# Gathering full tiles of sorted edges into a ring of 64 slots, read by items of tile and window

### What does this kernel compute?

```python
h = relu(layernorm(x))
proj = einsum('ni,rio->rno', h, weight)            # 8 relations in layer one, 16 in layer two
m = (proj[etype, src] + bias) * edge_weight        # one row of 64 an edge
x = x + segment_sum(m, dst) + h @ loop_weight      # layer one
...
m = proj[etype16, src] * edge_weight
x = x + relu(segment_sum(m, dst))                  # layer two
...
# layers three (sums over neighbours with degrees) and four (typed attention, softmax by dst) follow
```

### What was edited?

The gathers, the weights and the scaling go by the 806 full tiles of the sorted edges, into a ring of 64 slots. The one-hot tiles and the sums go by 832 items, each a tile and a window whose edges lie in it; a tile that spans two windows is two items, which read the same slot, found by a register. Records are loaded twice in layer one: tiles by one transfer a group, items by 16 into a small buffer. The records are written to HBM before the counts by window, and the first tiles' rows are loaded between the stores of the table. Step 50 (the steps count from 0 to 51) has 6 gathers, step 51 none. In layer four, edges outside an item's window are marked on both sides.

```diff
+        def load_rows(sp, g):
+
+            sp.dma_start(recs[:, bass.ds(g.n * G, G), :], records[bass.ds(g.n * (G * P), G * P), :].rearrange("(j p) r -> p j r", p=P)).then_inc(s_rows[g.half], 16)
...
+                if lay is L[0] and w == 16:
+                    sp.wait_ge(s_sorted, 1)
+                    for h in range(2):
+                        load_rows(sp, Group(0, h))
...
-                sp.dma_start(recs[:, bass.ds(g.n * G + k, 1), :].rearrange("p o r -> p (o r)"),
-                             records[bass.ds(starts[k], P), :]).then_inc(s_recs[g.half], 16)
+                sp.dma_start(item_recs[:, g.half * G + k, :], records[bass.ds(starts[k], P), :]).then_inc(s_recs[g.half], 16)
...
-            with pool.Fori(0, TURNS) as it:
-                for h in range(2):
-                    pool.wait_ge(lay.staged, it * 2 + (h + 1))
+            if k == 0:
+                pool.wait_ge(lay.summed, 1)
+            turns = EC // (RING // G * G)
+            with pool.Fori(0, turns) as it:
+                for q in range(RING // G):
+                    pool.wait_ge(lay.staged, it * (RING // G) + (q + 1))
                     pool.sem_inc(pool_held, 1)
-                    for j in range(G):
-                        pool.indirect_dma_start(ring[:, h, j, 0:D], None, table,
-                                                bass.IndirectOffsetOnAxis(stage_row[h][:, j:j + 1], 0)).then_inc(lay.gathered[h], 16)
+                    gather_group(pool, lay, table, q, G)
+            for n in range(turns * (RING // G), -(-EC // G)):
+                pool.wait_ge(lay.staged, n + 1)
+                gather_group(pool, lay, table, n % (RING // G), min(G, EC - n * G))
+
+        def gather_group(pool, lay, table, q, many):
+
+            for j in range(many):
+                at = (q * G + j) * DW
+                pool.indirect_dma_start(ring[:, at:at + D], None, table,
+                                        bass.IndirectOffsetOnAxis(stage_row[q % 2][:, j:j + 1], 0)).then_inc(lay.gathered[q % 2], 16)
...
+            pe.wait_ge(s_sizes, 1)
+
+            nc.tensor.matmul(sizes_at(0, 1), falls[:, :], ones[:, 0:1], start=False, stop=False, skip_group_check=True).then_inc(s_tiles, 1)
...
+                if w == WPB * (ACC_BANKS - 1):
+                    pe.wait_ge(s_falls, 1)
+                if w == NW - 1:
+                    pe.wait_ge(s_sizes, 2)
+                    nc.tensor.matmul(sizes_at(1, NB), totals[:, 0:NB], ones[:, 0:1], start=False, stop=False, skip_group_check=True).then_inc(s_tiles, 1)
...
+                    _, slots = nc.values_load_multi_w_load_instructions(
+                        slot_off[0:1, bass.ds(at, G)], engines=[pe.engine], min_val=0, max_val=(RING - 1) * DW,
+                        skip_runtime_bounds_check_because="slots are below RING")
...
-                        last = nc.tensor.matmul(acc[:, bass.ds(offs_[j], DW)], hot[h][:, j, :], ring[:, h, j, :],
+                        last = nc.tensor.matmul(acc[:, bass.ds(offs_[j], DW)], hot[h][:, j, :], ring[:, bass.ds(slots[j], DW)],
...
-            rows = (row8, row16)[k]
-
-            def stage(g):
+
+            def stage(g, rows=True):
 
                 ts = bass.ds(g.n * G, G)
                 dve.wait_ge(lay.summed, g.n)
                 dve.sem_inc(dve_held, 1)
                 if k == 0:
+                    if rows:
+                        dve.wait_ge(s_rows[g.half], (g.turn + 1) * 16)
+                        dve.sem_inc(dve_held, 1)
+                        stage_rows(g, k)
                     dve.wait_ge(s_recs[g.half], (g.turn + 1) * (16 * G))
                     dve.sem_inc(dve_held, 1)
-                    nc.vector.tensor_copy(row8[:, ts], recs[:, ts, 0])
-                    nc.vector.tensor_copy(row16[:, ts], recs[:, ts, 1])
-                    nc.vector.tensor_copy(weight[:, ts], recs[:, ts, 2].bitcast(F32))
-                    nc.vector.scalar_tensor_tensor(local[:, ts], winrow[:, ts], -float(P), recs[:, ts, 3], ALU.mult, ALU.add).then_inc(s_unpacked, 1)
+                    new = item_recs[:, g.half * G:(g.half + 1) * G, :]
+                    nc.vector.tensor_copy(row8[:, ts], new[:, :, 0])
+                    nc.vector.tensor_copy(row16[:, ts], new[:, :, 1])
+                    nc.vector.scalar_tensor_tensor(local[:, ts], winrow[:, ts], -float(P), new[:, :, 3], ALU.mult, ALU.add).then_inc(s_unpacked, 1)
                     dve.wait_ge(s_unpacked, g.n + 1)
                     dve.sem_inc(dve_held, 1)
-                nc.vector.tensor_copy(stage_row[g.half][:, 0:G], rows[:, ts]).then_inc(lay.staged, 1)
-
-            def step(g, left=1):
+                elif rows:
+                    stage_rows(g, k)
+
+            def slots(g):
+
+                half_ring = g.turn % 2 if isinstance(g.turn, int) else g.turn & 1
+                return ring[:, bass.ds(half_ring * (2 * G * DW) + g.half * (G * DW), G * DW)].rearrange("p (g c) -> p g c", c=DW)[:, :, 0:D]
...
-                        stage(g.next())
+                        stage(g.next(), many == G)
...
-                    nc.vector.tensor_copy(hot[g.half][:, few, :], hotb[g.half][:, few, :])
-                dve.wait_ge(lay.gathered[g.half], (g.turn + 1) * (16 * G))
+                    last = nc.vector.tensor_copy(hot[g.half][:, few, :], hotb[g.half][:, few, :])
+                if many == 0:
+                    last.then_inc(s_weighed, 1)
+                    return
+                dve.wait_ge(lay.gathered[g.half], g.turn * (16 * G) + 16 * many)
                 dve.sem_inc(dve_held, 1)
-                nc.vector.tensor_tensor(ring[:, g.half, :, 0:D], ring[:, g.half, :, 0:D], weight[:, ts].unsqueeze(2).broadcast_to([P, G, D]), ALU.mult).then_inc(s_weighed, 1)
-
-            stage(Group(0, 0))
-            nc.vector.memset(ring[:, :, :, D:DW], 1.0)
+                weight = recs[:, ts, 2].bitcast(F32)
+                nc.vector.tensor_tensor(slots(g), slots(g), weight.unsqueeze(2).broadcast_to([P, G, D]), ALU.mult).then_inc(s_weighed, 1)
+
+            stage(Group(0, 0), k == 1)
+            nc.vector.memset(ring.rearrange("p (s c) -> p s c", c=DW)[:, :, D:DW], 1.0)
             with dve.Fori(0, TURNS - 1) as it:
                 step(Group(it, 0))
                 step(Group(it, 1))
-            step(Group(TURNS - 1, 0))
-            step(Group(TURNS - 1, 1), left=0)
+            step(Group(TURNS - 1, 0), many=TAIL)
+            step(Group(TURNS - 1, 1), left=0, many=0)
             dve.wait_ge(lay.done, 1)
+
+        def stage_rows(g, k):
+
+            nc.vector.tensor_copy(stage_row[g.half][:, 0:G], recs[:, bass.ds(g.n * G, G), k]).then_inc(L[k].staged, 1)
...
-            sp.wait_ge(s_sorted, 1)
             for h in range(2):
                 load_group(sp, Group(0, h))
             with sp.Fori(1, TURNS) as it:
                 for h in range(2):
-                    sp.wait_ge(s_recs[h], it * (16 * G))
+                    sp.wait_ge(s_unpacked, it * 2 + (h - 1))
                     sp.sem_inc(sp_held, 1)
+                    load_rows(sp, Group(it, h))
...
-            after(nc.vector.tensor_scalar(win_i, raw_dst, 7, None, ALU.arith_shift_right))
-            after(nc.vector.tensor_copy(win, win_i))
+            dve.sem_inc(s_sizes, 1)
...
+            nc.vector.tensor_copy(falls_i[:, :], sizes_at(0, 1)).then_inc(s_falls, 1)
...
+            after(nc.vector.tensor_scalar(win_i, raw_dst, 7, None, ALU.arith_shift_right))
+            after(nc.vector.tensor_copy(win, win_i))
+
+            for w in range(NB):
+                if w >= 4:
+                    steps.wait(but=3)
+                steps.then(nc.vector.tensor_scalar((isb, cum, picked, pos)[w % 4], win, float(w), None, ALU.is_equal, ALU.add, accum_out=totals[:, w:w + 1]))
+            steps.wait()
+            dve.sem_inc(s_sizes, 1)
+            dve.wait_ge(s_rows[0], 16)
+            stage_rows(Group(0, 0), 0)
+            dve.wait_ge(s_tiles, 2)
+            after(nc.vector.tensor_copy(small[0:NB, 0:1], sizes_at(1, NB)))
+            dve.sem_inc(s_sizes, 1)
+            dve.wait_ge(s_tiles, 3)
+
+            first_at, end_at, first_tile, whole, up, tile_end = (small_i[0:NB, i:i + 1] for i in range(6))
+            nc.vector.tensor_copy(first_at, sizes_at(2, NB))
+            after(nc.vector.tensor_tensor(end_at, small[0:NB, 0:1], sizes_at(2, NB), ALU.add))
+            nc.vector.tensor_scalar(first_tile, first_at, 7, None, ALU.arith_shift_right)
+            nc.vector.tensor_scalar(whole, end_at, 7, None, ALU.arith_shift_right)
+            after(nc.vector.tensor_scalar(up, end_at, float(P - 1), None, ALU.add))
+            after(nc.vector.tensor_scalar(tile_end, up, 7, None, ALU.arith_shift_right))
+            after(nc.vector.tensor_tensor(small[0:NB, 1:2], tile_end, first_tile, ALU.subtract))
...
+            after(nc.vector.tensor_scalar(slot_off, start_i[:, :], 7, RING - 1, ALU.arith_shift_right, ALU.bitwise_and))
```

(94 more changed lines are left out.)

### What did one profiled run look like?

The page is one execution under the profiler, slowest core; times in us unless marked ns, Lnnn a source line. Parts: engine busy times, 40 slices in busy tenths (PEclk is TensorE's granted clock), DMA queues, the critical chain, the costliest instruction groups (busy, mean ns, idle before and its releaser), DMA issues.

```text
span 3819.9 us, 92254 instructions
## 1 busy us (share of the span) xinstructions
PE 3037.8 (80%) x31706; PEld 2785.4 (73%) x31710; DVE 2357.0 (62%) x4455; ACT 525.2 (14%) x1865; POOL 2532.3 (66%) x2528
## 2 busy tenths in 40 slices
PE   5888888888886777888787786786888888888875
PEld 3788887888875677888787776454777777777765
DVE  8777777777775677777777676344444444444444
ACT  2111112211112112211111211110000000000000
POOL 1777777777772777777777775005777777777761
PEclk8888989999888889888889887797555555555555
DMA  4322223111115211111111113843222222222230
GB/s 127 47 45 46 47 46 64 43 42 43 43 43 134 62 41 46 45 41 41 41 41 42 49 41 59 340 168 127 71 78 71 76 72 77 71 77 71 78 52 23
DMA packets 248188, 264.51 MB, mean 69 GB/s; under 512 B 176784, under 2 KB 177680, under 8 KB 247872
## 3 DMA queue, kind: packets, MB, share of 16 engines
q0 software_dynamic: 80688, 112.24, 14.9%
q1 hardware_dynamic: 155414, 109.43, 9.4%
q10 hardware_dynamic: 12026, 42.13, 2.8%
HBM read 185.79 MB, written 77.77 MB: 69 GB/s over the span
## 4 chain that ended last, share of the span: by engine, by line
POOL 57%; issue 23%; PE 8%; SPq 4%; DVE 3%; DMA 3%; ACT 1%; POOLq 0%; DVEq 0%; ACTq 0%
POOL kvT L585 35%; POOL scratch L1402 21%; SPq L429 3%; PE acc L731 1%; PE work L692 1%; PE acc L1142 1%; PE acc L701 1%; DMA scratch<-counts 1%; DMA table<-evac 1%; DMA kvT<-table,stage_row 1%; PE work L1160 1%; SPq L425 0%; PE work L628 0%; PE acc L1351 0%; POOL split_sums L1407 0%
## 5 line engine op out<-in xcount | busy, mean ns | idle before, releaser
L585 POOL DMA_INDIRECT kvT<-table,stage_row x1664 | 1678.1, 1008 | 624.9 <-issue 528.8
L692 PE MATMUL work<-scratch 128*128 128x128 bf16 x20800 | 1338.1, 230 | 253.0 <-ACT work L523 155.5
L692 PEld LDWEIGHTS work<-scratch 128*128 128x128 bf16 x20800 | 1298.6, 104 | 291.3 <-issue 290.9
L969 DVE TENSOR_SCALAR scratch<-iotas,stage_f 128x1664 bf16<-128x1664 f16 x1664 | 1039.4, 685 | 222.3 <-PE work L692 215.4
L1402 POOL DMA_INDIRECT scratch<-table,stage_row x832 | 834.6, 1003 | 510.6 <-issue 266.7
L701 PE MATMUL acc<-kvT,scratch 128*128 128x65 f32 x3328 | 506.0, 323 | 159.8 <-DVE kvT L976 136.9
L701 PEld LDWEIGHTS acc<-kvT,scratch 128*128 128x128 f32 x3328 | 490.3, 238 | 177.2 <-issue 177.2
L1351 PE MATMUL acc<-kvT,scratch 128*128 128x68 f32 x1664 | 368.7, 423 | 69.2 <-issue 69.2
L1351 PEld LDWEIGHTS acc<-kvT,scratch 128*128 128x128 f32 x1664 | 358.8, 332 | 78.8 <-issue 78.8
L1308 PE MATMUL work<-q_parts,scratch 128*128 x2496 | 323.2, 232 | 77.5 <-issue 72.8
L1308 PEld LDWEIGHTS work<-q_parts,scratch 128*128 128x128 bf16 x2496 | 259.5, 104 | 149.7 <-issue 93.3
(11 more groups left out here) (261 smaller groups left out, 1341.3 us busy)
## 6 DMA issues: line engine op xcount, KB each, us to landing
kvT<-table,stage_row POOLq DMA_INDIRECT x1664
scratch<-locals_t SPq DMA_DIRECT2D x52, 512.0 KB, 3.8
counts<-digits ACTq DMA_DIRECT2D x25, 832.0 KB
scratch<-counts SPq DMA_DIRECT2D x25, 832.0 KB, 7.7
counts<-digits ACTq DMA_DIRECT2D x25, 768.0 KB
scratch<-counts SPq DMA_DIRECT2D x25, 768.0 KB, 8.9
recs<-records SPq DMA_DIRECT2D x832, 2.0 KB
table<-evac SPq DMA_DIRECT2D x26, 512.0 KB, 2.8
```

The source lines that it names most:

```text
L585: pool.indirect_dma_start(ring[:, h, j, 0:D], None, table, bass.IndirectOffsetOnAxis(stage_row[h][:, j:j + 1], 0)).then_inc(lay.gathered[h ...
L692: last = nc.tensor.matmul(bank(s // 4)[:, s % 4 * P:(s % 4 + 1) * P], wide[(h * G + j) % WIDE][:, s * P:(s + 1) * P], hotb[h][:, j, :], st ...
L969: last = nc.vector.tensor_scalar(wide[(g.half * G + j) % WIDE], iotas[:, :], stage_f[g.half][:, 0, j:j + 1], None, ALU.is_equal)
```

### How fast was the old version?

| | |
|---|---|
| median of 3 runs | 3824.76 us (3823.7 to 3825.08) |
| profiled execution | 3821.74 us, span 3819.9 us |
| TensorE busy | 3037.8 us (80%) |
| VectorE busy | 2357.0 us (62%) |
| GpSimd busy | 2532.3 us (66%) |
| chain that ended last, GpSimd at the gathers of layers one and two | 35% |
| chain that ended last, issue | 23% |
| gathers of layer one, first start to last start | 82.26 to 1177.25 us |

### Did it help?

Change in run time: +4.5%.

The kernel takes 4000.92 us (median of 5 runs, 3974.38 to 4011.06) against 3824.76 us before: 1.0454 times as long, 95% interval 1.0429 to 1.0479. It is 4.5% slower, and outside the range given. The profiled execution has a span of 3972.5 us, 152.6 us longer than before.

A forecast was written before the change was run, and what follows sets the result against it. The prediction took GpSimd's gathers to bound layers one and two, with the added TensorE work hidden under slack: 3824.8 - 13.5 (ends) - 11.5 (start) = 3800 us, range 3783 to 3826 us.

The forecast's parts named there:

- GpSimd sets the pace by its gathers: Layers one and two: 832 gathers a layer, started back to back, 1.32 us each, 21 us a group of 16.
- 3.5 us of slack: Layers one and two: a step of VectorE and TensorE takes some 3.5 us less than a group of gathers.
- The 1.75 us a wait: Issue ahead of TensorE's accumulation: 177.2 us in 101 waits before; as much again was to fit unseen in each step.
- The way to the other side: Registers and dynamic reads lengthen TensorE's step past a gather group: 1 us in 104 steps, about 3904 us; slower: 0.12.
- The gain of about 25 us at the start and the ends: Layers one and two: about 13.5 us saved at their ends and 11.5 us by the earlier start.
- the 11.5 us at the start of layer one: Earlier records and staging: second gather group begins near 91 us instead of 103.3, so about 11.5 us arrive, not 20.
- the 6.26 us at its end: End of layer one: VectorE's 6.26 us wait for the last gather goes, as the last two steps run without gathers.
- fewer gathers would bring little: Removing 26 gathers a layer, 34 us of GpSimd each, saves about 13.5 us together, not 68, as 52 item groups remain.
- 7.21 us: End of layer two: VectorE's 7.21 us wait for the last gather goes, as the last two steps run without gathers.

### Why was the prediction wrong?

**The main cause.** TensorE loads 16 slot registers, 1.10 us, right before each of 104 accumulations, the sums of 16 scaled tiles. The old kernel with only this load and the reads through it took 3995.5 us against 3828.15 us on the same chip (1.0429); the changed kernel took 1.0454 of its own before, without the slot registers 3809.34 us (0.9946), and with the load moved to the start of the group, the reads unchanged, 3840.51 us (1.0041). The change is slow because of this load in this place: TensorE's idle time before the accumulations that no engine caused went from 22.8 to 175.4 us, and its matmuls ran at a lower clock behind the gaps.

**That GpSimd sets the pace by its gathers, so other engines have room.** Right for the kernel before: VectorE waited for gathers 302.5 us in all. Without slot registers that picture is back, with 291.0 us of such waits. It failed as a premise for a change that adds work elsewhere, because the room was small.

**That the registers fit under 3.5 us of slack.** The prediction charged the 16 registers a group at 1.75 us, took VectorE's 302.5 us in 87 waits as a slack of 3.5 us a step, and so put the cost at nothing. This is the step that failed. It had three faults:

- The slack was VectorE's. TensorE waited for the scaled tiles in 53 of 104 steps, 136.9 us in all, 1.3 us a step on average. In 48 others it reached the accumulation late and stood 0.48 us with the tiles ready: those steps had no room. The two lines of the view of waits before:

```profile
PE acc L701 <- DVE kvT L976: 136.9, 53, 8.4
...
PE acc L701 <- issue: 22.8, 48, 0.8
```

- The price was taken from the wrong row. The 1.75 us a wait was idle time of the weight loads, not the duration of a register load. The load had a row of its own in the trace of before, 1.11 us for 16 values, and ahead of the accumulation little hides it: the gap grew from 0.47 to 1.76 us (medians of those that no engine caused). The Trainium skill, "DMA: Bandwidth & Descriptors", section "Latency and other measured facts", gives a floor of about 600 ns for a `tensor_load`; this trace has 1.10 us for one of 16 values, and that counts.
- The clock was left out. In the last step of layer two, 1.29 us more gap made the step 3.45 us longer than without the slot registers (20.38 against 16.93 us), since the 224 matmuls of the step ran at a mean granted clock of 0.83 instead of 1.00. The Trainium skill, "TensorE: Matmul & The Clock Gate", section "What's actually happening", says that the array's clock follows how busy it has been and is halved when idle; the rows agree that it falls, here with gaps of 1.76 us between bursts: 0.73 in the accumulation behind such a gap, 1.00 in that behind 0.47 us.

With such steps the gathers no longer set the pace: VectorE's waits for them fell from 302.5 to 11.4 us. A step of layer one, from accumulation to accumulation, went from 21.2 to 23.1 us and of layer two from 21.5 to 22.6 us, 51 times each: 155 us, where the profiled span grew by 152.6 us. VectorE stages a group only after the sum two groups back, so TensorE's delay went on to VectorE (229.9 us of waits) and to GpSimd (150.2 us).

**The way to the other side.** It was named: registers and reads that lengthen TensorE's step past a group of gathers, 1 us in each of 104 steps, 3904 us. The mechanism was right and the size too small: the steps grew by 1.9 and 1.1 us, and the time was 4001 us. Of its two halves the registers are to blame for most of the loss: with the same reads at a register's address and the load moved to the start of the group the kernel took 3840.51 us, 1.0041 of before.

**The gain of about 25 us at the start and the ends.** The size came out near once the load is away, 18.8 us between the medians (3828.15 - 3809.34), but in good part by luck, for the trace without slot registers does not show it where it was counted. Of the 11.5 us at the start of layer one nothing arrived: the first accumulation began at 108.94 us, before at 106.38. Nor did the 6.26 us at its end: the last gather was issued 19 us earlier than before (1158.22 against 1177.25 us), yet the last accumulation began 5 us later (1191.86 against 1186.71), as the last two groups of items still had their full steps to go. That fewer gathers would bring little was right. Only in layer two did the loop, from first to last accumulation, get shorter by what was counted: 7.5 us (1089.8 against 1097.2), where 7.21 us were expected. The two profiled spans differ by 6.5 us (3819.9 and 3813.4); what makes up the rest of the 18.8 us stays open. In the changed kernel itself the second group of gathers began 8.3 us earlier, where 11.5 us were counted, since the first step began 5.5 us later (86.94 against 81.48 us).

**What stays open.** The other 31.2 us between the load moved early (3840.51 us) and no slot registers (3809.34 us) are placed only in part. Between these two traces, whose spans differ by 25.3 us, TensorE's idle time before the block products grew by 118.1 us with the load moved early (365.9 against 247.8 us; the part that no engine caused went from 16.6 to 76.1 us), and the products were busy 32.8 us longer (1383.7 against 1350.9). Before the accumulations it idled 65.9 us less (76.9 against 142.8), and they were busy 64.3 us less (435.1 against 499.4). That is 20.7 us in sum and fits a load that is hidden only in part, but no run shows it: neither a place further inside the products nor the reads without a load behind them was tried.

### What carries over to other kernels?

Price a register load on TensorE by its own row, and look where it stands in the queue: against the kernel without it and its reads, the same load of 1.10 us cost 5% in front of a dependent accumulation (1.0454 / 0.9946) and 1% at the start of the group (1.0041 / 0.9946). Slack belongs to an engine: before work is added to one, count how often that engine itself waits, not how long its neighbour does. A gap on TensorE is not charged at its own length when the clock falls with it.

### What was not expected of the hardware?

At the end of layer two a gap of 1.76 us before every accumulation went with a lower granted clock of TensorE, and one of 0.47 us did not. Behind the first, 32 accumulating matmuls took 4.98 and 4.89 us in the last two steps, behind the second 3.78 us; the mean granted clock over the step was 0.83 and 1.00. So 1.29 us of idle time made a step 3.45 us longer. It was not so in every step: over both layers of the changed kernel 92 accumulations stood behind a gap of 1.6 to 1.9 us, of which 77 took 4.61 us or more and 15 took 3.78 us; without slot registers 62 stood behind a gap under 0.6 us, of which 53 took at most 3.78 us. The length of one gap does not tell it, for in the kernel before, the accumulation that began at 2300.04 us, behind a gap of 1.56 us and soon after one of 3.51 us, still took 3.78 us. A second dynamic address in a matmul, on the other hand, showed no price in the matmul itself: a median of 275 ns with it and without it, once the load was out of the way, though the register instruction ahead of it took 55 ns instead of 37 ns.
